# A fused conditioned block: two of its three feed-forward weights requested later on the load queue

### What is the reference?

```python
def _L2_cond_ref(x, t, ..., W_q, W_k, W_v, W_o, ..., gate_w, hidden_w, out_w, out_b, ...):
    a_alpha = (t @ attn_alpha_w.T)[:, None, :]
    x = x + a_alpha * _attention(_ada_rmsnorm(x, t, ...), W_q, W_k, W_v, W_o)   # 16 heads of 16
    f_alpha = (t @ ffn_alpha_w.T)[:, None, :]
    return x + f_alpha * _swiglu(_ada_rmsnorm(x, t, ...), gate_w, hidden_w, out_w, out_b)

def _swiglu(x, gate_w, hidden_w, out_w, out_b):                                 # 256 -> 1024 -> 256
    return jax.nn.silu(x @ gate_w.T) * (x @ hidden_w.T) @ out_w.T + out_b
```

### What was edited?

The loads of `hid` and `out` leave their place right behind `gate` and are issued behind the read-back of the second half's rows, and ahead of the small `mrow` transfers. Nothing else is different: the same bytes, the same queue, the same waits at the users.

```diff
             sp.wait_ge(S["gen_ps"], NCHUNK)
-            for n in ("gate", "hid", "out"):
-                load(fw_raw[n][:], dram[f"{n}_wT"], f"{n}_loaded")
+            load(fw_raw["gate"][:], dram["gate_wT"], "gate_loaded")
 
             sp.wait_ge(S["qk_lo"], 2)
             store_parts(sp, "k", 0)
...
             sp.wait_ge(S["stored1"], 32)
             for n in "qk":
                 load_rows(sp, n, 1)
+            for n in POOL_FFN:
+                load(fw_raw[n][:], dram[f"{n}_wT"], f"{n}_loaded")
 
             for i, c in enumerate(ROW_PAIRS):
                 sp.wait_ge(S["mrow"], i + 1)
                 for s in range(2):
                     row = STRIP * s + MAX_ROW
                     sp.dma_start(qpad[row:row + 1, 2 * c + s].bitcast(F32),
                                  mrow[KT * s:KT * (s + 1), c].bitcast(F32)).then_inc(mrow_sem[c], 16)
```

### What does the profiler show before the change?

One profiled execution on the slowest core, in us unless ns is written; L12 is line 12 of the kernel. 1 busy time (PEld: TensorE's weight loads), 2 busy tenths in 40 slices (PEclk: granted clock), 3 DMA queues, 4 the chain that ended last, 5 costly groups with the idle time before them and its releaser, 6 DMA issues.

```text
span 211.1 us, 3075 instructions; the slowest of 8 cores (205.8 to 211.1 us)
## 1 busy us (share of the span) xinstructions
PE 183.2 (87%) x1138; PEld 124.2 (59%) x1138; DVE 138.1 (65%) x294; ACT 98.9 (47%) x152; POOL 61.6 (29%) x68
## 2 busy tenths in 40 slices
PE   4979999998895688895998998979897999999990
PEld 1467655565532145584765445443487999999850
DVE  0678996918648335897688779660157787887552
ACT  2465222211411115374298558758973764355442
POOL 4303000010236508654403993994160000000000
PEclk9999999999999999999699999999999999999999
DMA  4999999999999659924572000000000000000002
GB/s 110 270 317 371 332 335 329 356 338 349 338 340 341 208 188 251 359 66 130 197 198 63 2 1 4 0 1 1 3 0 0 3 0 3 2 2 3 0 0 101
DMA packets 7808, 31.21 MB, mean 148 GB/s; under 512 B 1344, under 2 KB 2032, under 8 KB 5232
## 3 DMA queue, kind: packets, MB, share of 16 engines
q1 hardware_dynamic: 7360, 29.95, 43.2%
q10 hardware_dynamic: 432, 1.05, 1.6%
HBM read 28.35 MB, written 2.62 MB: 147 GB/s over the span
## 4 chain that ended last, share of the span: by engine, by line
PE 53%; DMA 16%; DVE 10%; ACT 8%; SPq 7%; issue 2%; POOL 1%; POOLq 1%; ACTq 0%; DVEq 0%
PE pair L1024 17%; SPq L324 7%; DMA chunk<-in_gen_w 6%; PE pair L1261 6%; PE pair L1247 5%; PE gate_ps L1024 4%; PE val_ps L1024 4%; PE pair L1240 4%; PE gen_down_ps L1055 4%; DMA up_raw<-in_up_wT 4%; DMA q_parts<-q_stage 3%; PE y_ps L1105 2%; DMA k_parts<-k_stage 2%; DMA kring<-k_parts 2%; ACT pbuf L494 1%
## 5 line engine op out<-in xcount | busy, mean ns | idle before, releaser
L931 DVE TENSOR_REDUCE mx<-pair 128x1 f32<-128x512 f32 x64 | 41.1, 686 | 11.4 <-PE pair L1240 11.1
L494 ACT ACTIVATE pbuf<-pair 128x1024 f32<-128x1024 f32 x32 | 31.9, 1021 | 19.2 <-PE pair L1247 10.8
L1240 PE MATMUL pair<-kring,qpad 128*128 128x512 f32 x64 | 24.8, 435 | 5.4 <-DMA kring<-k_parts 3.5
L1247 PE MATMUL pair<-qpad,kring 128*128 128x512 f32 x64 | 20.9, 417 | 1.1 <-ACT pbuf L494 1.1
L1240 PEld LDWEIGHTS pair<-kring,qpad 128*128 128x128 f32 x64 | 12.3, 194 | 15.2 <-DVE mx L931 5.3
L1261 PE MATMUL pair<-pbuf,vaug 128*32 128x512 f32 (+1 forms) x160 | 15.4, 512 | 0.0
L1247 PEld LDWEIGHTS pair<-qpad,kring 128*128 128x128 f32 x64 | 11.6, 193 | 6.1 <-ACT pbuf L494 3.3
L1055 PE MATMUL gen_down_ps<-chunk,cond 128*32 128x512 f32 x96 | 12.6, 603 | 1.6 <-DMA chunk<-in_gen_w 1.6
L494 ACT ACTIVATE p_hi<-pf 128x256 fp32r<-128x256 f32 x16 | 6.7, 418 | 12.1 <-DVE pf L706 12.1
L494 ACT ACTIVATE qT<-qT_ps 128x1024 bf16<-128x1024 bf16 x4 | 4.1, 1018 | 17.3 <-PE qT_ps L1095 17.3
L390 POOL TENSOR_TENSOR rows_lo<-xres,rows_hi 128x256 fp32r<-128x256 f32 x3 | 2.0, 679 | 34.8 <-DVE rows_hi L787 34.8
(11 more groups left out here) (249 smaller groups left out, 461.4 us busy)
## 6 DMA issues: line engine op xcount, KB each, us to landing
chunk<-in_gen_w SPq DMA_DIRECT2D x16, 1024.0 KB, 18.8
up_raw<-in_up_wT SPq DMA_DIRECT2D x4, 512.0 KB, 9.2
down_raw<-in_down_wT SPq DMA_DIRECT2D x1, 1024.0 KB, 13.4
fgate_raw<-in_gate_wT SPq DMA_DIRECT2D x1, 1024.0 KB, 6.7
fhid_raw<-in_hid_wT SPq DMA_DIRECT2D x1, 1024.0 KB, 10.4
fout_raw<-in_out_wT SPq DMA_DIRECT2D x1, 1024.0 KB, 12.5
k_parts<-k_stage SPq DMA_DIRECT2D x2, 512.0 KB, 4.7
qpad<-q_parts SPq DMA_DIRECT2D x6, 128.0 KB, 3.0
```

The source lines that it names most:

```text
L494: return nc.scalar.activation(out, in_, fn, **kw)
L931: v.tensor_reduce(mx[:, n:n + 1], mx_bank((hd, qt)), AX, ALU.max).then_inc(S["mx"], 1)
L1240: mm(mx_bank((hd, qt)), qpad[:, hd, qt * P:(qt + 1) * P], kring[:, hd // 2, :], start=True, stop=True) \
L1247: ins = mm(st_ps[kt % 2][:, hd % 2], kring[:, c, kt * P:(kt + 1) * P], qpad[:, hd, :], start=True, stop=not by_diag)
```

### What were the times without the change?

| what | value |
|---|---|
| time before, median of 3 runs | 213.09 us (212.62 to 213.73) |
| the profiled execution: time, span of its slowest core | 212.91 us, 211.1 us |
| spans of the eight cores | 205.8 to 211.1 us |
| busy share of the span: PE, VectorE, ScalarE, GpSimd | 87%, 65%, 47%, 29% |
| DMA: moved on the core, mean rate | 31.21 MB, 148 GB/s |
| SyncE's wait for the last generator product, 60 to 130 us | 13.1 us |
| GpSimd's first use of `hid`, of `out` | 121.50 us, 135.31 us |
| the only wait put down to the small `mrow` DMAs | 0.4 us, once |

### What did the forecast say?

Between generator and pair 2, SyncE's queue was taken to lead TensorE; `mrow` behind two weights starts pair 2 3.4 us later, the faster store's 2 us already counted: 213.1 + 3.4 = 216.5 us, range 211.8 to 219.5 us.

### What happened to the run time?

New time over old: 1.035, so slower.

The changed kernel takes 220.53 us (median, 220.22 to 221.19) beside 213.07 us for the kernel before: a ratio of 1.035, 95% interval 1.032 to 1.039, so 7.5 us slower. The forecast was 216.5 us with a range up to 219.5 us. The direction was right and the size a little under half of what was measured. The profiled execution has spans of 213.8 to 218.4 us (before 205.8 to 211.1 us), and the slowest core is now core 6, not core 0.

The account below looks back on a forecast made before the run.

Parts of the forecast that it names:

- That the row of maxima lands behind both weights, at about 117.5 us, and pair 2 starts 3.4 us late: On SyncE's queue `mrow` lands behind both weights at about 117.5 us; scores, begun at 114.1 us before, come 3.4 us later.
- That the kernel gets 2 us back from a faster store of q: Store of the first half's q rows, 5.82 us before against 3.5 us for a like later store, gives about 2 us.
- That the time lost is the time by which pair 2 starts late: In the attention behind pair 2's start, TensorE's in most links, little of the 3.4 us is regained.
- The sum: Whole kernel: 213.1 us before plus 3.4 us of later pair 2 start gives 216.5 us.
- That the queue serves its transfers in order, and that this is why: On SyncE's queue weights had landed one after the other, at 6.7, 10.4 and 12.5 us, so `mrow` lands behind both.
- That the loss could vanish if the small transfers overtook the weights: Other side: small transfers overtake or weights drain faster, leaving the store's 2 us: 211.3 us; chance of over 0.5% faster 0.15.

### Why the prediction named the right direction and half the size

*Main cause.* Pair 2 is the first pair of heads whose row of maxima SyncE has to write into `qpad`. The two small transfers that do it, 4 KB in all, were issued right behind two megabytes of weights, and landed together with the last of these: on core 0 7.99 us after the second one's issue, at 117.86 us, with the last weight at 118.0 us. TensorE, which takes its work in order, stood still for 4.4 to 6.8 us on the eight cores. With the same weights issued just behind the two small transfers the kernel took 212.85 us and not 220.5 us: this place in the order is worth the whole loss. With one megabyte ahead of them and not two, it took 216.17 us.

*That the row of maxima lands behind both weights, at about 117.5 us, and pair 2 starts 3.4 us late.* Right on the core it was worked out from, core 0: 117.91 us, 3.8 us late. Its terms miss a little both ways: the weights were issued by 109.0 us, not 110, the last landed at 118.0 us, not 117, and the small transfers came with it and not half a microsecond behind.

*That the kernel gets 2 us back from a faster store of q.* This step held on about half of the cores and failed on the others. The store of the first half's q rows did fall from 5.82 to 2.65 us on core 0, and the second half's rows landed about 1.9 us earlier there. But of the seven cores whose chain shows the store before the change, only four had had a slow one (5.05 to 5.82 us); on the other three it took 2.85 to 2.95 us before, too, so the change had nothing to give there. The slow ones were issued with 2.9 to 3.5 us to go until the last weight landed, the quick ones with 0.5 to 1.6 us. Counted from the store's issue, pair 2 started 2.8 to 3.5 us later on the four and 7.1 to 7.3 us later on the three. The prediction set the gain of one core against a loss that all cores have. Before, cores with a quick store had time in hand; now all eight need 30.7 to 33.5 us for this stretch, and in the profiled execution the core that was last to store q set the end. That was core 6, at 86.41 us, 2.05 us later than core 0 had been before.

*That the time lost is the time by which pair 2 starts late.* This step left out a term. In the two waits, for the rows and for the row of maxima, the granted clock fell to 0.50 on every core, 1.2 of 2.4 GHz, and TensorE came out of it slow: the first pair of score products took 1.22 us where it takes 0.47 us. From pair 2's start to the first finished group it took 14.7 us on the mean of the eight cores after the change and 12.6 us on the seven whose chain shows it before, 2.1 us more. With matmuls of no use put into its waits, TensorE was at full clock from pair 2's start on every core, the same stretch took 12.8 us on the mean, and the kernel 218.06 us, 2.5 us less. The Trainium skill (TensorE: Matmul & The Clock Gate, section "HAM oscillation — how this bites in real kernels") describes a kernel that falls to the low clock in each wait for a DMA and starts the next work cold; this trace agrees, with 0.50 on core 0 from 112 to 118 us, nearly all of it a wait, and 0.72 in the six microseconds behind it.

*The sum.* From the slowest core before (core 0) to the slowest after (core 6) the span grew by 7.3 us: 3.3 us from the store's issue to pair 2's scores (33.04 - 29.76), 2.0 us of half clock (14.53 - 12.54), and 2.05 us by the later store. The 3.4 us of the prediction is the first of these three alone. The third lies ahead of all that the change touches: on core 6 the generator ended 0.5 us later (75.12 and 74.60 us), and the products behind it ran at a granted clock of 0.50 from 77 to 79 us, where core 0 had had 1.00, 1.5 us more. Core 4 had stored q as late as 85.94 us before, by the same half clock, but its quick store had hidden it. So that this third part fell on the slowest core is partly chance; the loss as a whole is not. On the mean of the eight cores the span grew by 7.4 us, 6.9 us of it between the store's issue and the first finished group.

*That the queue serves its transfers in order, and that this is why.* This was too narrow, and not quite so: on six of the eight cores the small transfers landed ahead of the last weight, by up to 0.7 us, on the other two up to 0.4 us behind it. With the weights on ScalarE's queue, issued about 2.5 us sooner, the kernel took 220.41 us; TensorE then waited 7.7 to 9.4 us for the second half's rows, which were in flight on SyncE's. With the two small transfers alone on SyncE's queue and the weights on the other, they still landed 5.25 to 6.32 us after the second one's issue on cores 4 to 7, which is 6.0 to 7.1 us after the first one's; in the kernel before, with only the rows in flight, TensorE began the scores on core 0 without a wait 3.4 us after the first one's issue. So a small transfer is held up by the backlog of the DMA engines whichever queue it came by; whether the order within a queue adds up to a microsecond to that, these runs don't settle. The Trainium skill (DMA: Bandwidth & Descriptors, section "Issuing engines are not separate DMA queues") says that transfers started by ScalarE, SyncE or GpSimd end up on the same 16 DMA engines; the 220.41 us agree. Another section of that page of the Trainium skill ("Queues, rings and completion order") has the completion signal of a transfer land only behind the earlier writes of its DMA engine, across queues; signals that come at most 1.2 us ahead of the last weight's in these two kernels fit this, but no run here parts the landing of the data from that of its signal.

*That the loss could vanish if the small transfers overtook the weights.* They overtook no more than the tail of the last one, by at most 1.6 us in any of the kernels that issued them behind. And had they, little would have been left to win: with the small transfers issued ahead of the weights, the kernel came out equal to the one before (ratio 0.997 to 1.004), not 2 us faster. (The 211.3 us that the prediction gives for this case is 213.1 us less 1.8; by its own 2 us it would be 211.1 us.) On the slowest core of that run the rows landed 2.2 us earlier, and a longer wait for them (2.9 us where it had been 1.0 us) took the clock down; on others the next pair's small transfer now stood behind the weights and cost up to 2.2 us. With TensorE kept busy in that wait the time was still 212.73 us, so the clock is not all of it, and the shares stay open.

### What carries over to other kernels?

Before a bulk load is moved to a later place, list the small transfers that will be issued behind it while it is in flight, and who waits for each: here such a transfer landed at most 1.6 us ahead of the bulk's end, and another queue did not help (220.41 and 221.06 us, beside 220.53 us on one queue). Put the small ones first, which took back the whole loss here (212.85 us), or try to give the bulk a stretch in which nothing small is awaited, which no run here does. Read a gain on the cores that don't have the trouble as well as on the slowest one, and add to every stall of TensorE that brings its clock down what the next work costs at half clock.

### What was not expected of the hardware?

Two megabytes on ScalarE's queue held up transfers on SyncE's queue too: the last of the rows, 128 KB each, landed 10.00 us after its issue where it had been 3.50 us, and 4 KB alone took 5.25 us or more, on the weights' own queue 6.18 to 7.99 us. And with the small transfers issued first, where TensorE never waited for pair 2's row, it still ran pair 2 at half clock on the slowest core (pairs of score products of 0.85 us, not 0.47 us), behind a wait of 2.9 us for the rows.
